# Degree-only blocks of an adjacency row loaded two blocks wide

**Trace summary.** How to read it: one execution, slowest core, us unless ns; L and a number is a source line. 1 busy time by engine, 2 the same in 40 slices (tenths; PEclk the granted TensorE clock), 3 DMA queues, 4 the chain that set the end, 5 groups by cost and what they waited for, 6 DMA issues and landing times.

```text
span 1084.7 us, 9597 instructions
## 1 busy us (share of the span) xinstructions
PE 932.0 (86%) x2528; PEld 461.6 (43%) x2528; DVE 720.8 (66%) x1190; ACT 349.3 (32%) x917; POOL 33.0 (3%) x40
## 2 busy tenths in 40 slices
PE   0085697697698797998989999999998989999996
PEld 0032242243243342434444444444455666757543
DVE  1255467566566659667585857576569897959586
ACT  5623422522432342231403030201035343535144
POOL 0000000000000000000000000000000000000122
PEclk9998899799799999999999999999999999999998
DMA  9999989979989899899999898998878787788494
GB/s 316 332 389 390 353 299 408 382 292 396 346 306 391 320 349 418 331 395 362 355 376 354 370 365 371 335 352 353 308 289 328 269 321 259 289 324 315 179 338 176
DMA packets 88889, 363.34 MB, mean 335 GB/s; under 512 B 9872, under 2 KB 10000, under 8 KB 56080
## 3 DMA queue, kind: packets, MB, share of 16 engines
q1 hardware_dynamic: 86544, 358.72, 86.8%
q10 hardware_dynamic: 2304, 4.20, 1.0%
HBM read 358.68 MB, written 4.19 MB: 335 GB/s over the span
## 4 chain that ended last, share of the span: by engine, by line
PE 62%; DMA 28%; ACT 4%; DVE 2%; issue 2%; SPq 1%; POOL 0%; POOLq 0%; DVEq 0%; ACTq 0%
PE prod L520 50%; DMA natural<-adj_n 17%; DMA stream<-adj_t 11%; ACT natural L419 4%; PE prod L528 3%; PE prod L532 3%; PE prod L530 3%; PE support L503 1%; PE deg_ps L510 1%; DVE lo L665 1%; SPq L355 1%; DVE pair_sum L616 1%; PE turned L542 1%; SPq L377 0%; POOL rstd L403 0%
## 5 line engine op out<-in xcount | busy, mean ns | idle before, releaser
L520 PE MATMUL prod<-stream,scaled 128*128 128x512 f32 x1296 | 599.4, 616 | 83.0 <-DMA stream<-adj_t 81.5
L520 PEld LDWEIGHTS prod<-stream,scaled 128*128 128x128 f32 x1296 | 248.8, 197 | 408.3 <-issue 329.4
L419 ACT ACTIVATE natural<-natural 128x512 f32<-128x512 f32 x312 | 196.1, 629 | 324.1 <-DMA natural<-adj_n 323.6
L616 DVE TENSOR_TENSOR pair_sum<-stream 128x1024 f32<-128x1024 f32 x120 | 146.4, 1220 | 109.0 <-DMA stream<-adj_t 107.6
L645 DVE TENSOR_TENSOR out_acc<-prod,out_acc 128x512 f32<-128x512 f32 x224 | 151.5, 685 | 85.9 <-PE prod L520 85.9
L520 PE MATMUL prod<-cache,scaled 128*128 (+1 forms) x432 | 190.7, 596 | 8.0 <-ACT scaled L431 8.0
L520 PEld LDWEIGHTS prod<-cache,scaled 128*128 128x128 f32 x432 | 82.3, 191 | 108.8 <-issue 100.3
L616 DVE TENSOR_TENSOR pair_sum<-cache 128x1024 f32<-128x1024 f32 x58 | 70.7, 1220 | 82.6 <-DMA cache<-adj_t 81.1
L622 DVE TENSOR_TENSOR quad_sum<-pair_sum 128x512 f32<-128x512 f32 x162 | 110.9, 685 | 1.9
L455 ACT ACTIVATE hi<-stream 128x512 fp32r<-128x512 f32 x144 | 82.3, 623 | 84.8 <-PE prod L532 43.1
L431 ACT ACTIVATE scaled<-support,d_is 128x128 f32<-128x128 f32 x64 | 18.2, 368 | 275.6 <-issue 245.8
(11 more groups left out here) (35 smaller groups left out, 265.2 us busy)
## 6 DMA issues: line engine op xcount, KB each, us to landing
stream<-adj_t SPq DMA_DIRECT2D x198, 1024.0 KB, 7.2
natural<-adj_n SPq DMA_DIRECT2D x312, 256.0 KB, 5.8
cache<-adj_t SPq DMA_DIRECT2D x58, 1024.0 KB, 9.4
xt<-x_t SPq DMA_DIRECT2D x16, 256.0 KB, 2.6
cache<-x_n SPq DMA_DIRECT2D x16, 256.0 KB, 5.2
out<-cache ACTq DMA_DIRECT2D x16, 256.0 KB, 2.7
w_sb<-weight SPq DMA_DIRECT2D x1, 64.0 KB, 1.8
```

Of the source, the lines that this page charges most:

```text
L419: nc.scalar.activation(block_in, block_in, ACT.Copy, accum_out=far_parts[:, b, n:n + 1])\
L520: ins = nc.tensor.matmul(prod[:, bank, :], s_k[:, b, :], chunk(b), start=(b == 0), stop=(b == B - 1))
L616: nc.vector.tensor_tensor(pair_sum[:, :, :], chunk[:, 0:2, :], chunk[:, 2:4, :], ALU.add).then_inc(pair_done, 1)
```

**Starting point.**

| | before |
|---|---|
| runs | 1084.04, 1084.88, 1093.33 us |
| median | 1084.88 us |
| span of the profiled execution | 1084.7 us |
| TensorE busy | 932.0 us (86%) |
| VectorE busy | 720.8 us (66%) |
| ScalarE busy | 349.3 us (32%) |
| bytes moved | 363.34 MB, mean 335 GB/s |
| degree-only loads | 312 of 256 KB, median 5.8 us from issue to landing |
| streamed loads | 198 of 1024 KB, median 7.2 us |
| chain that ended last | TensorE 62%, DMA 28% (degree-only loads 17%, streams 11%), ScalarE 4% |

**Reference program.**

```python
degree = jnp.sum(adj, axis=1)
d_is = degree ** (-0.5)
normalized_adj = d_is[:, None] * adj * d_is[None, :]
support = x @ weight
out = normalized_adj @ support
x = _layernorm(x + out, axis=-1)
```

**Patch.** The host packs the natural layout in row pieces of 1024 columns. A far load now covers two neighbouring blocks (128 x 1024, 512 KB, 4 KB per partition) where it used to cover one (128 x 512, 256 KB, 2 KB per partition); a row that starts in the middle of a pair begins with single blocks. The ring for them has 4 places of 1024 columns in place of 6 of 512, and ScalarE sums each place with one instruction. The mixing of far and kept loads among the streams goes by bytes. The load of the features `x_t` for the next row moves from the head of a step to the middle of it. For space, `quad_sum` has one buffer in place of two (with a wait on the row sum before it is written), and `OLD` is 10 in place of 12. The constants of the model behind VectorE's order change.

```diff
-FAR_RING = 6
+FAR_RING = 4
+FAR_W = 2
-LOAD_TIME = 0.85
-LOAD_LATENCY = 0.55
+LOAD_TIME = 0.74
+LOAD_LATENCY = 0.6
-OLD = 12
+OLD = 10
...
+def far_pieces(r):
+    first = r + NEAR + 1
+    pieces = []
+    while first < S:
+        end = min(S, first - first % FAR_W + FAR_W)
+        pieces += [(first, end - first, b) for b in range(B)]
+        first = end
+    return pieces
...
-    head = cached_count(k) + 1
-    extras = far[:head] + kept + far[head:]
-    out, room, extras = streams[:RING] + extras[:head], streams[RING:-TAIL], extras[head:]
-    for i, s in enumerate(room):
-        out += extras[len(extras) * i // len(room):len(extras) * (i + 1) // len(room)]
-        out.append(s)
+    head = FAR_W * (cached_count(k) + 1)
+    extras = [(what, 1 / FAR_W if what[0] == "far" else 1.0) for what in far[:head] + kept + far[head:]]
+    first = FAR_W * (cached_count(k) + 1) if far else cached_count(k) + 1
+    out, room, extras = streams[:RING] + [e for e, _ in extras[:first]], streams[RING:-TAIL], extras[first:]
+    total, put = sum(w for _, w in extras), 0.0
+    for i, stream in enumerate(room):
+        while extras and (put < total * (i + 1) / len(room) - 1e-6 or i == len(room) - 1):
+            out.append(extras[0][0])
+            put += extras.pop(0)[1]
+        out.append(stream)
...
-            loads_end = begin + LOAD_TIME
+            share = far_pieces(k + 1)[m][1] / (B * 1.0) if kind == "far" else 1.0
+            loads_end = begin + LOAD_TIME * share
...
-        quad_sum = sb("quad_sum", [P, 2, C])
+        quad_sum = sb("quad_sum", [P, C])
...
-                if k >= 0 and k + 1 < S:
-                    load_xt(k + 1)
...
+                    if n == stream_count(k) // 2 and 0 <= k < S - 1:
+                        load_xt(k + 1)
...
-                        for b in range(B):
-                            z = B * far_seen + b
-                            if z >= FAR_RING:
-                                sp.wait_ge(natural_summed, z - FAR_RING + 1)
-                            sp.dma_start(natural[:, z % FAR_RING, :],
-                                         adj_n[r, r + NEAR + 1 + n, b])\
-                                .then_inc(natural_loaded[z % FAR_RING], 16)
-                        far_seen += 1
+                        first, blocks, b = far_pieces(r)[m]
+                        z = far_before(r) + m
+                        if z >= FAR_RING:
+                            sp.wait_ge(natural_summed, z - FAR_RING + 1)
+                        at = first % FAR_W * C
+                        sp.dma_start(natural[:, z % FAR_RING, 0:blocks * C],
+                                     adj_n[r, first // FAR_W, b, :, at:at + blocks * C])\
+                            .then_inc(natural_loaded[z % FAR_RING], 16)
...
-                    nc.scalar.activation(block_in, block_in, ACT.Copy,
-                                         accum_out=far_parts[:, b, n:n + 1])\
-                        .then_inc(natural_summed, 1)
+                nc.scalar.activation(piece, piece, ACT.Copy,
+                                     accum_out=far_parts[:, b, n // B:n // B + 1])\
+                    .then_inc(natural_summed, 1)
...
+                if added[0]:
+                    dve.wait_ge(row_added, added[0])
-                nc.vector.tensor_tensor(row_acc(r) if first else quad_sum[:, n % 2, :],
+                nc.vector.tensor_tensor(row_acc(r) if first else quad_sum[:, :],
...
-        "adj_n": np.ascontiguousarray(blocks.transpose(0, 3, 1, 2, 4, 5)).reshape(S, S, B, P, C),
+        "adj_n": np.ascontiguousarray(adj.reshape(S, B, P, S // FAR_W, FAR_W * C).transpose(0, 3, 1, 2, 4)),
```

More of the change, by code:

```diff
@@ L74, in far_count, with far_before @@
     return max(0, S - 1 - NEAR - r)
+def far_pieces(r):
[6 more added lines that the diff above has]
+    return pieces
+def far_before(r):
+    return sum(len(far_pieces(t)) for t in range(r))
 def kept_count(r):
@@ L107, in load_order @@
     kept = [("kept", d) for d in range(kept_count(k + 1))] if k + 1 < S else []
-    far = [("far", n) for n in range(far_count(k + 1))] if k + 1 < S else []
+    far = [("far", n) for n in range(len(far_pieces(k + 1)))] if k + 1 < S else []
     if k < 0:
@@ L111, in load_order @@
         while kept or far:
-            out += kept[:1] + far[:3]
-            kept, far = kept[1:], far[3:]
+            out += kept[:1] + far[:3 * FAR_W]
+            kept, far = kept[1:], far[3 * FAR_W:]
         return out
     streams = [("stream", m) for m in range(stream_count(k))]
-    head = cached_count(k) + 1
-    extras = far[:head] + kept + far[head:]
-    out, room, extras = streams[:RING] + extras[:head], streams[RING:-TAIL], extras[head:]
-    for i, s in enumerate(room):
-        out += extras[len(extras) * i // len(room):len(extras) * (i + 1) // len(room)]
-        out.append(s)
+    head = FAR_W * (cached_count(k) + 1)
[8 more added lines that the diff above has]
+        out.append(stream)
     return out + streams[-TAIL:]
@@ L204, in gnn_layernorm @@
         minus_half = sb("minus_half", [P, B])
-        far_parts = sb("far_parts", [P, B, S])
+        far_parts = sb("far_parts", [P, B, S // FAR_W])
         far_sum = sb("far_sum", [P, B])
@@ L217, in gnn_layernorm @@
         row_acc_new = sb("row_acc_new", [P, S - OLD, C])
-        with nc.sbuf_tensor("natural", [P, FAR_RING, C], F32) as natural:
+        with nc.sbuf_tensor("natural", [P, FAR_RING, FAR_W * C], F32) as natural:
             with nc.sbuf_tensor("row_acc_old", [P, OLD, C], F32) as row_acc_old:
@@ L331, in load_x_res @@
                     .then_inc(xres_loaded[p % XR], 16)
-            far_seen = 0
             load_xt(0)
             for k in range(-1, S):
-                if k >= 0 and k + 1 < S:
-                    load_xt(k + 1)
                 if k == S - 2:
@@ L342, in _ @@
                         load_x_res(p)
-                for kind, m in load_order(k):
+                for n, (kind, m) in enumerate(load_order(k)):
+                    if n == stream_count(k) // 2 and 0 <= k < S - 1:
+                        load_xt(k + 1)
                     if kind == "stream":
@@ L370, in _ @@
                     if kind == "far":
-                        r, n = k + 1, m
-                        for b in range(B):
-                            z = B * far_seen + b
-                            if z >= FAR_RING:
-                                sp.wait_ge(natural_summed, z - FAR_RING + 1)
-                            sp.dma_start(natural[:, z % FAR_RING, :],
-                                         adj_n[r, r + NEAR + 1 + n, b])\
-                                .then_inc(natural_loaded[z % FAR_RING], 16)
-                        far_seen += 1
+                        r = k + 1
+                        first, blocks, b = far_pieces(r)[m]
[6 more added lines that the diff above has]
+                            .then_inc(natural_loaded[z % FAR_RING], 16)
         @block.gpsimd
@@ L408, in _, with sum_far_piece @@
         def _(act):
-            far_seen = [0]
-            def sum_far_chunk(r, n):
+            def sum_far_piece(r, n):
                 if n == 0 and r > 0:
                     act.wait_ge(far_reduced, r)
[L415 to L418, removed]
-                    nc.scalar.activation(block_in, block_in, ACT.Copy,
-                                         accum_out=far_parts[:, b, n:n + 1])\
-                        .then_inc(natural_summed, 1)
-                far_seen[0] += 1
+                first, blocks, b = far_pieces(r)[n]
+                z = far_before(r) + n
+                act.wait_ge(natural_loaded[z % FAR_RING], 16 * (z // FAR_RING + 1))
+                piece = natural[:, z % FAR_RING, 0:blocks * C]
+                nc.scalar.activation(piece, piece, ACT.Copy,
+                                     accum_out=far_parts[:, b, n // B:n // B + 1])\
+                    .then_inc(natural_summed, 1)
             def scale_support(r):
@@ L440, in scale_support @@
                     act.wait_ge(row_parts_ready, OLD)
-                    act.wait_ge(natural_summed, B * sum(far_count(t) for t in range(S)))
+                    act.wait_ge(natural_summed, far_before(S))
                 act.wait_ge(scaled_ready, B * (r + 1))
@@ L477, in _ @@
                     if kind == "far":
-                        sum_far_chunk(k + 1, m)
+                        sum_far_piece(k + 1, m)
                     if kind == "stream":
@@ L606, in add_row @@
                 ins = nc.vector.tensor_tensor(row_parts[:, :] if last else row_acc(r),
-                                              row_acc(r), quad_sum[:, n % 2, :], ALU.add)
+                                              row_acc(r), quad_sum[:, :], ALU.add)
                 ins.then_inc(row_parts_ready if last else row_added, 1)
@@ L669, in sum_far @@
             def sum_far(r):
-                dve.wait_ge(natural_summed, B * sum(far_count(t) for t in range(r + 1)))
```

(3 more changed lines are left out.)

**Predicted.** The prediction took loads to bound the kernel up to about 600 us, then TensorE. Its gains, 7 (first row) + 25 (later steps) + 10 (feature load), rounded down to 40, gave 1045 us, range 1025 to 1070.

**Effect.** Change in run time: -3.7%.

| | before | after |
|---|---|---|
| median | 1089.11 us (4 runs, 1084.04 to 1093.75) | 1048.13 us (4 runs, 1047.32 to 1048.88) |
| span of the profiled execution | 1084.7 us | 1046.8 us |

The ratio is 0.9628, with a 95% interval of 0.9587 to 0.967: the change makes the kernel 3.3 to 4.1% faster. The median of before is now that of four runs; three gave the 1084.88 us above.

The account below looks back on a forecast made before the run.

Parts of the forecast that it names:

- the low rate as a cost per 2 KB line: Degree-only loads: excess time per MB is paid per 2 KB line; 4 KB lines save 7 us (first row) plus 25.
- The feature load: At the border between steps: moving SyncE's feature load saves 1 to 2 us in each of seven steps, about 10 us.
- The single sum of ScalarE: First row: one sum over 1024 columns pays the 186 ns once, so ScalarE's 322 GB/s limit no longer holds it back.
- once TensorE is the limit: After about 600 us: a TensorE-bound step takes 55.04 us of products; nothing can be gained in the last third.
- The way to a slower kernel: Coarser pieces and VectorE's new order finish degrees 1.5 us later in each of twelve steps: 1103 us; chance of slower 0.08.

**Why the prediction came out right, with the wrong main term.**

The forecast was 1045 us and the time is 1048.13 us, but two of its terms were off in opposite directions.

**The main cause.** The kernel is faster because 2 MB in place of 1.5 MB of degree-only blocks can be on their way at once, and because SyncE no longer stands at the feature load between steps. Without any wide load, the kernel before with the feature load moved and 8 places of one block in place of 6 took 1047.27 us, with the feature load moved alone 1074.07 us. The change's ring of 4 places of two blocks holds those 2 MB. So depth is worth 27 us there, and 25 us where 8 places were cut back to 6 in a kernel with the new load order (1042.06 to 1066.87 us). For the changed kernel itself depth is what is left over: with the feature load put back it was still 26 us faster than the kernel before (1065.21 against 1091.54 us), and neither the longer lines nor the larger pieces gave that (1047.94 us with 2 KB lines, 1042.06 us with single blocks in 8 places). A ring of 3 wide places was not run.

**The step that failed: the low rate as a cost per 2 KB line.** The prediction saw 336 to 347 GB/s where many degree-only blocks are loaded, at a DMA share of 0.96, against 414 where there are hardly any. It put the difference down to short lines, worth 7 us in the first row and 25 in the steps; the first row became 3.0 us shorter. With 2 KB lines put back into the same 512 KB transfers the kernel took 1047.94 us, against 1048.13 us with 4 KB lines (0.9596 and 0.9628 of the kernel before, each good to about 0.005): the line's length is worth nothing that can be measured. The low rate was that of a ring with too few bytes in flight. With single blocks of 2 KB lines, the first row moved 340 GB/s through 6 places and 392 GB/s through 8. With 4 KB lines and the same 2 MB it moved only 367 GB/s, so the longer lines did not help even there; why it moved less is open. That the sum still came out is luck: the term for lines was 32 us, and a term that the prediction didn't have, depth, was worth 25 to 27. The Trainium skill ("DMA: Bandwidth & Descriptors", Specifications) puts the smallest transfer for line rate at 512 B, by which 2 KB lines are long enough. The kernel's time agrees: 1047.94 us with 2 KB lines, 1048.13 with 4 KB.

**The feature load, put at 10 us, was right in its mechanism and too small.** It was sized at 1 to 2 us in each of seven steps, because the ring's own wait follows close behind. With it put back alone the changed kernel took 1065.21 us, and moved alone in the kernel before it gave 1074.07 against 1091.54 us: 14 to 17 us, of which the two traces of the kernel before, with the load at the head of a step and in its middle, show 9 in the first twelve steps and 6 behind them. The trace of before shows what was missed: three streams are issued at 209.2 us and then none until after 222.8 us, though one more place of the stream ring comes free with each chunk multiplied.

**The single sum of ScalarE, said to no longer hold the first row back, had no such part.** The limit of 322 GB/s added the 629 ns of a sum and the 186 ns of its read-out. ScalarE's timeline of the kernel before shows that they overlap, in its second and fourth line:

```profile
50.29 0.63 ACT L419 ACTIVATE natural<-natural 128x512 f32<-128x512 f32 x1 [0.22 <-DMA natural<-adj_n]
50.82 0.19 ACT L419 ACTIVATION_READ_ACCUMULATOR natural<-natural 128x1 f32 x1
50.95 0.63 ACT L419 ACTIVATE natural<-natural 128x512 f32<-128x512 f32 x1
51.48 0.19 ACT L419 ACTIVATION_READ_ACCUMULATOR natural<-natural 128x1 f32 x1
```

A sum begins every 0.66 us, so 0.262 MB / 0.66 us = 397 GB/s could pass. With 312 sums of one block and 8 places the first row moved 392 GB/s, kept loads among them.

**What held.** In the changed kernel nothing was gained once TensorE is the limit (a step of products takes 55.04 us in both traces), and the last stretch takes 292 and 291 us. The way to a slower kernel, degrees that finish later by coarser pieces and VectorE's new order, did not occur: each of the first four steps became shorter by 6 to 8 us. The single `quad_sum` buffer is seen in VectorE's groups, whose idle time before the quad sums rose from 1.9 to 17.4 us; a kernel with 17.0 us of it took 1042.06 us.

TensorE's own account closes. Its waits for streams fell from 81.5 to 52.7 us, its wait for `row_parts` from 41.9 to 39.7, and its busy time from 932.0 to 924.7 us, in all 38.3 us against 37.9 of span. Of the 7.3 us of busy time, 4.0 lie in the first step, where the granted clock (a mean of stretches at 1.2 and at 2.4 GHz) goes from 0.86 to 0.93 and TensorE's idle time from 21.2 to 17.5 us.

**What to carry to other kernels.**

When a stretch that is heavy in one kind of load moves fewer bytes than another, work out what its ring lets through (places times bytes over the time from issue to landing), and try a deeper one before blaming the form of the load, as the landing time itself changes with the depth (5.6 us with 6 places, 7.1 with 8): here a third more bytes in flight, in 256 KB transfers as before, was worth 25 us, and lines twice as long nothing. In a queue that issues in order, look at every wait that stands ahead of loads it has nothing to do with; a small load moved behind the next four streams gave 14 to 17 us. A change that alters width and depth at once needs a run with each alone.

**What the runs showed of the hardware.**

A DMA share of 0.96 is not full. The first row with 2 KB lines moved 340 GB/s at 0.96 with 6 places and 392 GB/s at 1.03 with 8, 15% more bytes for a rise of 0.07 in the share, with loads of the same form. Longer lines did take a little less of the DMA engines' time: in the same 512 KB transfers the loads' queue was busy 89.4% of 1042.6 us (932 us) with 2 KB lines, and 88.3% of 1046.8 us (924 us) with 4 KB; these 8 us do not show in the kernel's time.
